# Late expert weights loaded raw into their final place, row loads before the last store of x, and four rows in a partition at the end

**Trace summary.** One profiled execution on the slowest core, in us unless ns is written; L12 is line 12 of the kernel. 1 busy time (PEld: TensorE's weight loads), 2 busy tenths in 40 slices (PEclk: granted clock), 3 DMA queues, 4 the chain that ended last, 5 costly groups with the idle time before them and its releaser, 6 DMA issues. The chain is left out here.

```text
span 1308.8 us, 24464 instructions
## 1 busy us (share of the span) xinstructions
PE 1179.3 (90%) x7525; PEld 1029.3 (79%) x7525; DVE 966.2 (74%) x2582; ACT 890.6 (68%) x3209; POOL 513.1 (39%) x416
## 2 busy tenths in 40 slices
PE   4979999999999999999999999987779956799990
PEld 3868888888888888888888888876468845689890
DVE  7468878787888878787887778765885546677773
ACT  3479999889898998989898898873313323344440
POOL 3123334343333333333433433331027724467661
PEclk8789999999999999999999999998899978899995
DMA  8062111111111111111120000002015546577768
GB/s 295 1 185 71 30 36 30 36 31 35 39 29 36 30 36 32 33 39 29 28 68 2 2 1 2 1 1 81 1 56 173 187 151 143 110 121 126 123 108 269
DMA packets 78864, 91.71 MB, mean 70 GB/s; under 512 B 14417, under 2 KB 72754, under 8 KB 78258
## 3 DMA queue, kind: packets, MB, share of 16 engines
q1 hardware_dynamic: 62034, 68.75, 17.3%
q0 software_dynamic: 14448, 19.31, 8.9%
q10 hardware_dynamic: 2256, 2.10, 0.5%
HBM read 66.63 MB, written 40.66 MB: 82 GB/s over the span
## 5 line engine op out<-in xcount | busy, mean ns | idle before, releaser
L627 ACT ACTIVATE prob<-psum,nmx,rstd_q 128x256 f32<-128x256 f32 (+16 forms) x512 | 242.6, 520 | 0.0
L1081 POOL TENSOR_TENSOR prob<-prob,inv 128x512 f32<-128x512 f32 x64 | 83.1, 1298 | 299.1 <-DVE inv L820 299.1
L400 PE MATMUL psum<-w_split,h_now 128*128 128x512 f32 x384 | 159.8, 416 | 3.9 <-DVE h_now L875 3.9
L1085 POOL TENSOR_TENSOR rstd<-ms_eps,half_const 128x4 f32<-128x4 f32 x64 | 88.3, 1379 | 191.1 <-DVE ms_eps L786 191.1
L1576 POOL DMA_INDIRECT acc<-y_out,xs_t x79 | 124.2, 1572 | 97.1 <-DVE y_out L1813 92.1
L402 PE MATMUL psum<-w_split,h_now 128*128 128x512 f32 x384 | 153.8, 401 | 0.0
L401 PE MATMUL psum<-w_split,h_now 128*128 128x512 f32 x384 | 153.4, 400 | 0.0
L607 ACT ACTIVATE squares<-qk_tok 128x128 f32<-128x128 f32 x512 | 152.1, 305 | 0.7 <-DVE qk_tok L779 0.4
L455 PEld LDWEIGHTS psum<-probT,v_ring 128*128 128x128 f32 x1024 | 119.2, 192 | 13.0 <-ACT probT L649 13.0
L455 PE MATMUL psum<-probT,v_ring 128*128 128x128 f32 x1024 | 126.9, 277 | 0.0
L627 ACT ACTIVATION_READ_ACCUMULATOR prob<-psum,nmx,rstd_q 128x1 f32 x512 | 122.1, 238 | 0.0
(11 more groups left out here) (299 smaller groups left out, 3629.9 us busy)
## 6 DMA issues: line engine op xcount, KB each, us to landing
xs<-in_pads SPq DMA_DIRECT2D x45, 273.0 KB, 3.4
xs_t<-xs SPq DMA_DIRECT2D x79, 136.5 KB, 2.6
x_acc<-in_w_ex SPq DMA_DIRECT2D x9, 608.0 KB, 5.8
w_stage<-in_w_groups SPq DMA_DIRECT2D x48, 96.0 KB, 1.9
acc<-in_pads SPq DMA_DIRECT2D x2, 2176.0 KB, 14.7
stage<-in_w_ex SPq DMA_DIRECT2D x7, 608.0 KB, 4.6
sh_raw<-in_w_sh SPq DMA_DIRECT2D x1, 2304.0 KB, 8.3
x_acc<-in_x SPq DMA_DIRECT2D x2, 1024.0 KB, 7.1
```

Of the source, the lines that this page charges most:

```text
L400: t.matmul(out, lhs[1], rhs[0], start=start, stop=False)
L627: ins = a.activation(prob[:, h, lo:hi], psum[:, SC_BANK + h, lo:hi], ACT.Exp, bias=nmx[:, c, h:h + 1], scale=rstd_q[:, h:h + 1], accum_out ...
L1081: g.tensor_tensor(prob[:, heads, at], prob[:, heads, at], bc(inv[:, 0, heads], 2, 2 * P), ALU.mult).then_inc(s["prob_ready"], 1)
L1085: g.tensor_tensor(rstd[:, 0, :], ms_eps[:, 0, :], half_const[:, 0:HG], ALU.pow).then_inc(s["rstd_ready"], 1)
```

**Old kernel.**

| what | us |
|---|---|
| time, median of 3 runs | 1312.12 (1308.37 to 1313.27) |
| time of the profiled execution | 1310.54 |
| its span | 1308.8 |
| last scatter of rows, start and length | 1058.06, 0.96 |
| first load of a tile's rows issued | 1065.65 |
| first load of a late expert issued | 1069.66 |
| last load of a late expert issued | 1119.58 |
| adds on GpSimd: the 1st, 9th and 13th start | 1080.24, 1109.12, 1127.72 |
| the last add starts | 1276.84 |
| first load of the end issued | 1282.45 |
| first of the four final stores issued | 1294.38 |

**Task.**

```python
h = layernorm(x) * (1 + cb) + sb
probs = softmax(h @ router_w.T)
top_vals, top_idx = top_k(probs, 4)          # then normalised to sum 1
comb = zeros(N, 16).at[arange(N)[:, None], top_idx].add(top_vals)
g = einsum('nh,ehi->eni', h, w_gate)         # 256 x 176 for each expert
u = einsum('nh,ehi->eni', h, w_up)
y = einsum('eni,eih->enh', silu(g) * u, w_down)
routed = einsum('enh,ne->nh', y, comb)
shared = silu(h @ sh_gate) * (h @ sh_up) @ sh_down
x = x + gb * (routed + sigmoid(h @ sh_gate_w) * shared)
```

**Modification.** The nine late experts are no longer staged over `x_acc`. Their first 960 raw columns are loaded into the place where the low part will stand, and the last 256 raw columns of all nine come in one transfer into a new buffer `raw_both` behind `w_ex`. ScalarE then makes the high part with two copies in place of one, and VectorE writes the low part over the raw one. With no place shared, the loads wait for nothing but the split of expert 6. The first four row loads wait for the last matmul of the shared part and for the scatters; the common transfer, two late experts, the last store of x, four more row loads and the seven remaining experts follow in that order in SyncE's queue. GpSimd's adds still wait for the four stores of x. At the end a partition holds four consecutive rows in place of rows that lie 128 apart.

```diff
@@ -1134,6 +1134,7 @@
...
             stage = at("stage", (NPREX - 1) * EXB, [P, 2, EX_COLS])
+            raw_both = at("raw_both", E * EXB, [P, E - NPREX + 1, HID])
             off = max(E * EXB, H2 + 32768 + 8 * SH_COLS + 16 * TG)
@@ -1156,7 +1157,6 @@
...
             y_tmp = ln_mod
-            stage_r = x_acc[:].rearrange("p t n -> p (t n)")
@@ -1205,15 +1205,15 @@
...
                      "router_done e_ready gate_done up_done silu_done su_done act_high act_low down_done y_step y_added acc_set "
-                     "ex_in0 ex_in1 exr_in0 exr_in1 exr_in2 ex_high ex_low scattered h_turned h_high h_split gu_done silu_r_done act_done a_turned a_high a_split "
+                     "ex_in0 ex_in1 both_in ex_high ex_low scattered h_turned h_high h_split gu_done silu_r_done act_done a_turned a_high a_split "
                      "y_done w_ready y_ready added0 added1 added2 fin_half fin_ready r_step pads_set")
...
             xs_in = [sem(f"xs_in{b}", ff) for b in range(NXS)]
+            raw_in = [sem(f"raw_in{e}", ff) for e in range(NPREX - 1, E)]
             G_BANK, U_BANK, Y_BANK = 0, 2, 4
...
             late_at = {3 * (k // 2) + 2 * (k % 2): NPREX - 1 + k for k in range(E - NPREX + 1)}
-            late_load = {t + NXS + 1: e + 3 for t, e in late_at.items() if e + 3 < E}
             split_at = {6: 0, 9: 1, 12: 2, 15: 3, 18: 4, 20: 5, 22: 6}
@@ -1225,20 +1225,6 @@
...
                 eng.wait_ge(f[f"added{t % NACC}"], 16 * (t // NACC + 1))
-
-            def stage_of(e):
-
-                if e < NPREX - 1:
-                    return stage[:, e % 2, :]
-                b = (e - NPREX + 1) % 3
-                return stage_r[:, b * EX_COLS:(b + 1) * EX_COLS]
-
-            def stage_sem(e):
-
-                if e < NPREX - 1:
-                    return f[f"ex_in{e % 2}"], 16 * (e // 2 + 1)
-                k = e - NPREX + 1
-                return f[f"exr_in{k % 3}"], 16 * (k // 3 + 1)
@@ -1249,8 +1235,12 @@
...
                     def load_expert(e):
-                        s_in, n = stage_sem(e)
-                        sp.dma_start(stage_of(e), d["w_ex"][e]).then_inc(s_in, 16)
+
+                        sp.dma_start(stage[:, e % 2, :], d["w_ex"][e]).then_inc(f[f"ex_in{e % 2}"], 16)
+
+                    def load_raw(e):
+
+                        sp.dma_start(w_ex[:, e, EX_COLS:].bitcast(F32), d["w_ex"][e][:, 0:EX_LOW]).then_inc(raw_in[e - NPREX + 1], 16)
@@ -1271,27 +1261,29 @@
...
                     store_acc(2)
+                    sp.wait_ge(f["down_done"], NGT)
+                    sp.wait_ge(f["scattered"], 16 * NT * TOPK)
+                    for t in range(4):
+                        load_xs(t)
+                    sp.wait_ge(f["ex_low"], NPREX - 1)
+                    sp.dma_start(raw_both[:], d["w_ex"][NPREX - 1:E].rearrange("e p n -> p e n")[:, :, EX_LOW:EX_COLS]).then_inc(f["both_in"], 16)
+                    load_raw(NPREX - 1)
+                    load_raw(NPREX)
                     store_acc(3)
-                    sp.wait_ge(f["acc_set"], 16 * NTG)
-                    sp.wait_ge(f["scattered"], 16 * NT * TOPK)
-                    for t in range(NXS):
+                    for t in range(4, NXS):
                         load_xs(t)
-                    for e in range(NPREX - 1, NPREX + 2):
-                        load_expert(e)
+                    for e in range(NPREX + 1, E):
+                        load_raw(e)
                     for t in range(NXS, NTILE):
                         load_xs(t)
-                        if t in late_load:
-                            sp.wait_ge(f["ex_low"], late_load[t] - 2)
-                            load_expert(late_load[t])
-                    out = d["out"].rearrange("(t p) n -> p t n", p=P)
                     for t in range(NTILE - NACC, NTILE):
...
                     for n in range(NTG):
-                        sp.dma_start(fin_a[:, n * TPG:(n + 1) * TPG, :], acc[0][n * TG:(n + 1) * TG, :].rearrange("(t p) n -> p t n", p=P)).then_inc(fin_in[n], 16)
-                        sp.dma_start(fin_c[:, n * TPG:(n + 1) * TPG, :], acc[2][n * TG:(n + 1) * TG, :].rearrange("(t p) n -> p t n", p=P)).then_inc(fin_in[n], 16)
+                        sp.dma_start(fin_a[:, n * TPG:(n + 1) * TPG, :], acc[0][n * TG:(n + 1) * TG, :].rearrange("(p t) n -> p t n", p=P)).then_inc(fin_in[n], 16)
+                        sp.dma_start(fin_c[:, n * TPG:(n + 1) * TPG, :], acc[2][n * TG:(n + 1) * TG, :].rearrange("(p t) n -> p t n", p=P)).then_inc(fin_in[n], 16)
                     for n in range(NTG):
                         sp.wait_ge(f["fin_ready"], n + 1)
-                        sp.dma_start(out[:, n * TPG:(n + 1) * TPG, :], fin_a[:, n * TPG:(n + 1) * TPG, :]).then_inc(f["out_stored"], 16)
+                        sp.dma_start(d["out"][n * TG:(n + 1) * TG, :].rearrange("(p t) n -> p t n", p=P), fin_a[:, n * TPG:(n + 1) * TPG, :]).then_inc(f["out_stored"], 16)
                     sp.wait_ge(f["out_stored"], 16 * NTG)
@@ -1502,11 +1494,15 @@
...
-                        s_in, n = stage_sem(e)
-                        act.wait_ge(s_in, n)
-                        if e == NPREX - 1:
-                            act.wait_ge(f["ex_low"], e)
-                        a.copy(w_ex[:, e, 0:EX_COLS], stage_of(e)).then_inc(f["ex_high"], 1)
+                        act.wait_ge(f[f"ex_in{e % 2}"], 16 * (e // 2 + 1))
+                        a.copy(w_ex[:, e, 0:EX_COLS], stage[:, e % 2, :]).then_inc(f["ex_high"], 1)
+
+                    def raw_high(e):
+
+                        act.wait_ge(raw_in[e - NPREX + 1], 16)
+                        act.wait_ge(f["both_in"], 16)
+                        a.copy(w_ex[:, e, 0:EX_LOW], w_ex[:, e, EX_COLS:].bitcast(F32))
+                        a.copy(w_ex[:, e, EX_LOW:EX_COLS], raw_both[:, e - NPREX + 1, :]).then_inc(f["ex_high"], 1)
@@ -1547,11 +1543,11 @@
...
                         if i in late_at:
-                            expert_high(late_at[i])
+                            raw_high(late_at[i])
                     for t in range(NTILE - NACC, NTILE):
...
                     for n in range(NTG):
-                        act.dma_start(fin_b[:, n * TPG:(n + 1) * TPG, :], acc[1][n * TG:(n + 1) * TG, :].rearrange("(t p) n -> p t n", p=P)).then_inc(fin_in[n], 16)
+                        act.dma_start(fin_b[:, n * TPG:(n + 1) * TPG, :], acc[1][n * TG:(n + 1) * TG, :].rearrange("(p t) n -> p t n", p=P)).then_inc(fin_in[n], 16)
@@ -1741,8 +1737,16 @@
...
                         both, half = slice(EX_LOW, EX_COLS), slice(P // 2, P)
-                        v.tensor_tensor(w_ex[half, e, both], stage_of(e)[half, both], w_ex[half, e, both].bitcast(F32), ALU.subtract)
-                        v.tensor_tensor(w_ex[:, e, EX_COLS:], stage_of(e)[:, 0:EX_LOW], w_ex[:, e, 0:EX_LOW].bitcast(F32), ALU.subtract).then_inc(f["ex_low"], 1)
+                        v.tensor_tensor(w_ex[half, e, both], stage[half, e % 2, both], w_ex[half, e, both].bitcast(F32), ALU.subtract)
+                        v.tensor_tensor(w_ex[:, e, EX_COLS:], stage[:, e % 2, 0:EX_LOW], w_ex[:, e, 0:EX_LOW].bitcast(F32), ALU.subtract).then_inc(f["ex_low"], 1)
+
+                    def raw_low(e):
+
+                        dve.wait_ge(f["ex_high"], e + 1)
+                        both, half = slice(EX_LOW, EX_COLS), slice(P // 2, P)
+                        v.tensor_tensor(w_ex[half, e, both], raw_both[half, e - NPREX + 1, :], w_ex[half, e, both].bitcast(F32), ALU.subtract)
+                        raw = w_ex[:, e, EX_COLS:].bitcast(F32)
+                        v.tensor_tensor(w_ex[:, e, EX_COLS:], raw, w_ex[:, e, 0:EX_LOW].bitcast(F32), ALU.subtract).then_inc(f["ex_low"], 1)
@@ -1828,7 +1832,7 @@
...
                         if i - 1 in late_at:
-                            expert_low(late_at[i - 1])
+                            raw_low(late_at[i - 1])
                     weigh_y(NTILE - 1)
```

**Outcome.** Run time went down by 1.1%.

The kernel after takes 1297.77 us (median of 4 runs, 1295.53 to 1300.01), the kernel before 1311.10 (median of 4, 1308.37 to 1313.27). The ratio is 0.9893 with a 95% interval of 0.9872 to 0.9915: about 14 us faster. The profiled spans are 1308.8 and 1297.3 us, 11.5 us apart.

The account below looks back on a forecast made before the run. Transfers and the chain through them, not TensorE, were taken to bound the kernel where the change acts. 1312 - 16 (first tiles) - 2 (end) = 1294 us; predicted 1295 us, range 1283 to 1309.

Parts of the forecast that it names:

- Row loads ahead of the last store of x: Start of the routed experts: first row loads no longer follow that store's landing, so they come about 3 us earlier, at 1062.
- The transfers as the floor of the head: First tiles: 7.2 MB ahead of the ninth tile's rows, at about 200 GB/s, take 36 us; those rows land at 1098.
- The ninth add at 1102, the thirteenth at 1111: First tiles: ninth add 7 us earlier, next four tiles at about 2.2 us each, 16 us gained by the thirteenth.
- In the tiles after that nothing changes: Tiles after the thirteenth add: pace unchanged, set by the adds and by 0.75 busy transfer engines.
- The end: Twelve loads and four stores at the end: 4 KB pieces in place of 1 KB save descriptors, perhaps 2 us.
- The sum: Whole kernel: 1312 us less 16 in the first tiles and 2 at the end gives 1294 us.
- The slower way that the prediction feared: First tiles: burst at 123 GB/s takes 59 us, ninth add 16 us later, kernel about 1326 us; slower by over 0.5%: 0.06.

**Why the prediction was right, and where its steps were not.**

**The main cause.** The kernel is faster, 1297.8 us against 1311.1, mainly because the raw weights of the late experts are now loaded without waiting for anything. The sorted rows are worked off as 79 tiles, each ended by an add on GpSimd, and nine experts' weights are loaded and split during the first of them. Before, these loads stood behind row loads that wait for adds, and behind the splitting of earlier experts; ScalarE waited 19.5 us in all for weights between 1055 and 1130 us, after the change 1.9 us. With the loads put back to their late points of issue and all else left as in the kernel after, ScalarE waited 16.3 us again and the kernel took 1307.3 us, a ratio of 0.9944 to the kernel before where the change gives 0.9893 and, in a second measurement, 0.9885. That is 7 to 8 us of about 14. In the traces it is 8 to 10 us at the 17th of the 79 adds (76.7 us behind the last scatter of rows, against 68.6 and 66.2 in two traces of the kernel after). The other way round, the loads issued at once but with the old order and the old end gave a ratio of 0.9927, and the 17th add at 70.5 us. The granted clock moved with the waits: from 1100 to 1110 us it was 0.66 in the kernel before, after 10 us in which TensorE had been busy 4.38 us, and 0.88 from 1130 to 1150; the kernel after had 1.00 in both stretches. How much of the gain came by way of the clock was not separated.

**Row loads ahead of the last store of x: predicted 3 us.** About right. The order alone, in the kernel before, put the first add 17.7 us behind the last scatter; two kernels with the old order and the old tile code had 22.2 and 20.9. The 17th add came at 77.2 in place of 82.8 and 79.6.

**The transfers as the floor of the head: this step failed.** The prediction let the 7.2 MB of weights, x and rows that stand ahead of the ninth tile's rows pass at 200 GB/s, so that these rows would come at 1098 us. The trace after ran at 408 GB/s from 1070 to 1080 us, twice that; by its slices, added up, about 7.3 MB had passed at 1081.3 us, 20.6 us after the burst began, and the load of the ninth tile's rows was issued at 1082.6. The 224 GB/s that the figure was taken from was the mean of a stretch, 1090 to 1100 us, in which the loads waited for each other: what was demanded there and not what the engines could move. The trace of before had slices of 389 and 398 GB/s at 1072 to 1076 us. The busy share would have misled too: the engines were 0.87 busy at those 224 GB/s, and 1.04 at 408. The fabric ceiling of 435 GB/s in the Trainium skill ("DMA: Bandwidth & Descriptors", Specifications) would have put the 7.2 MB at about 17 us, an estimate. The trace stays under that ceiling, with 408 GB/s over 10 us and a mean of about 354 over the 20.6 us.

**The ninth add at 1102, the thirteenth at 1111: right by number, by luck.** They started at 1099.8 and 1112.5, and 2.1 us of that lead lie ahead of the last scatter, where the kernel is unchanged. What set the pace there was not the transfers but, as the trace reads, VectorE, which the prediction left out: from 1084 to 1112 us it was busy 23.5 of 28 us (TensorE 20.6), and TensorE waited only once, 1.6 us, for rows. The transfers taken as twice too slow and the work of splitting taken as nothing cancelled. No run changed VectorE's work, so its share is read and not tested. A tile that also splits an expert gives it 0.42 + 1.16 us more to do, and the adds of such tiles came 3.14 us apart where two followed each other (1084.12, 1087.26; 1094.74, 1097.88), not at the 2.2 us that the prediction took.

**"In the tiles after that nothing changes": this step failed too.** A tile's work stayed the same, but its pace did not. In the first pair of traces tiles 17 to 79 took 145.1 us after the change and 137.8 before, so that 7.3 of the 14.2 us gained up to the 17th add were not seen in the span. The prediction called these tiles paced by the adds and by 0.75 busy transfer engines. Undisturbed they are paced by TensorE: it was busy 49.4 of 50 us from 1150 to 1200 us in the kernel before and 49.8 in the kernel with nine places for rows, but 47.1 in the kernel after. What holds it up there is a loop: a tile's add, its landing (4 to 5 us), which frees one of eight places for rows, the load of the rows of the tile eight further on (3 to 4 us), that tile, its add. Where this is slower than eight tiles, TensorE waits for rows, at most 1.0 us at a time (3.9 us in six waits, against 1.1 us in two before), and two adds then stand 3.1 to 3.8 us apart in place of 2.1 to 2.2. A ninth place for rows took all stops of over 2.9 us between adds away, brought the later tiles to 134.2 us and the kernel to 1288.2 us, 9.0 us under the kernel after on the same chip; the transfer engines were then 0.78 busy, so their 0.75 was no limit. How often eight places stop is partly chance: with the tile code of the kernel before these tiles took 137.8 us in one execution and 141.5 in another.

**The end: predicted 2 us, measured 2.7.** The layout of the twelve loads and four stores was also put alone into the kernel before. From the last add's start to the end of the kernel 27.4 us with four rows in a partition, 30.1 with one. Loads ran at 396 to 435 GB/s in pieces of 4 KB and at about 348 in pieces of 1 KB. The same page of the Trainium skill ("DMA: Bandwidth & Descriptors", Specifications) gives 512 B as the size from which a transfer runs at line rate; here 1 KB still cost a sixth of the rate, and the measurement decides.

**The sum.** 16 us in the first tiles and 2 at the end were forecast, 13.3 us came between the medians. At the 17th add the two traces after stand at 67.4 us on average and the two with the old tile code at 81.2, a gain of 13.8; with 2.7 at the end that makes 16.5, and the row loop gave some of it back: tiles 17 to 79 took 143.4 us on average in the two traces after, and 139.7 in the other two. The slower way that the prediction feared, a burst that runs at only 123 GB/s, did not occur.

The parts measured singly (ratios 0.9959 for the end, 0.9953 for the order, 0.9927 for the loads issued at once in the old order) add up to some 21 us, more than the 14 of the whole. The intervals are 4 to 9 us wide each, and the row loop absorbs part of any head start; how much is due to either stays open.

**What to carry to other kernels.**

A load that can only be issued after work on an earlier buffer is bound by that chain, whatever the transfer engines could do; give the data a place of its own (here the place that its own result will overwrite) and issue it all at once. Take the rate of a burst from the fastest slices of the trace, not from the mean of a stretch in which the loads wait for each other. After a head start, look for the ring of places that sets the steady pace: here one more place was worth 9.0 us, beside the 14 of the change itself.

**What the runs showed of the hardware.**

Nine weight loads and one common to all of them, issued without waiting for each other, ran at 408 GB/s over 10 us (1070 to 1080) beside the first tiles, and at 412 to 418 GB/s in the best slices of 1.875 us. The busy share of the transfer engines is no measure of bytes: it was 0.87 at 224 GB/s and 1.04 at 408. At the end, pieces of 4 KB gave 396 to 435 GB/s against 348 for pieces of 1 KB, and the last issues on SyncE's queue fell from 1.8 to 3.05 us each to 0.5 us. The clock granted to TensorE was 1.00 from 1130 us on in the kernel after, that is the upper of its two levels, 2.4 GHz, so it played no part in the slower later tiles.
